# The first self attention of a decoder: its order of steps, its layer norm and its weight loads

### What is the reference?

```python
def _layernorm(x, axis=-1, eps=1e-05):
    m = jnp.mean(x, axis=axis, keepdims=True)
    v = jnp.var(x, axis=axis, keepdims=True)
    return (x - m) / jnp.sqrt(v + eps)

def _L0_attn_ref(x, W_Q, b_Q, W_K, b_K, W_V, b_V, W_O, b_O):
    Q = jnp.einsum('btd,hkd->bthk', x, W_Q) + b_Q      # 16 heads of 64
    K = jnp.einsum('btd,hkd->bthk', x, W_K) + b_K
    V = jnp.einsum('btd,hkd->bthk', x, W_V) + b_V
    d_head = W_Q.shape[1]
    scores = jnp.einsum('bqhk,bshk->bhqs', Q, K) / jnp.sqrt(jnp.asarray(d_head, x.dtype))
    attn = jax.nn.softmax(scores, axis=-1)
    out_h = jnp.einsum('bhqs,bshk->bqhk', attn, V)
    return jnp.einsum('bqhk,hdk->bqd', out_h, W_O) + b_O

x = x + _L0_attn_ref(_layernorm(x, axis=-1), L0_attn_W_Q, ...)
x = x + _L0_xattn_ref(ctx_1024, _layernorm(x, axis=-1))      # context mixing, the next stage
```

### Which lines change?

Five semaphores replace three, so that the weights are waited for in three parts, and their issue is put in the order queries, keys, values, output. The norm's instructions stand inside the attention's block, with the second buffers of queries and keys as its scratch. TensorE's step becomes: turn, projections, mix, scores of the pair two ahead, values of the next pair, output projection. ScalarE and VectorE follow that order, and the mix has two buffers.

```diff
--- before.py
+++ after.py
@@ -263,7 +263,8 @@
     GB, GC = 4, 4 * S
     GROUPS, TILES = B // GB, 8
     SCORES, VALUES, TURN = 2, 4, 6
-    landed, pads_clear, banks_clear = (chip.sem("a0_" + k) for k in ("weights_landed", "pads_clear", "banks_clear"))
+    qk_landed, v_landed, out_landed, pads_clear, banks_clear = (
+        chip.sem("a0_" + k) for k in ("qk_landed", "v_landed", "out_landed", "pads_clear", "banks_clear"))
     made, kept_act, kept_dve = (chip.sem("a0_" + k) for k in ("made", "kept_act", "kept_dve"))
     scores_done, topped, shifted, exp_done, totalled, inverse_ready, probs_ready = (
         chip.sem("a0_" + k) for k in ("scores_done", "topped", "shifted", "exp_done", "totalled", "inverse_ready", "probs_ready"))
@@ -280,8 +281,10 @@
         q, k = ([sbuf("%s%d" % (n, u), [P, HJ, GC]) for u in range(2)] for n in "qk")
         v = [sbuf("v%d" % u, [P, 2, HJ * DH]) for u in range(2)]
         probs = [sbuf("probs%d" % u, [P, HJ, 2, SP]) for u in range(2)]
-        probs_t, mix = sbuf("probs_t", [P, HJ, P]), sbuf("mix", [P, HJ, GC])
+        probs_t, mix = sbuf("probs_t", [P, HJ, P]), [sbuf("mix%d" % u, [P, HJ, GC]) for u in range(2)]
         top, total, inverse = (sbuf(n, [P, 2, HJ]) for n in ("top", "total", "inverse"))
+        squares, roots = ([t[1].rearrange("p j c -> p (j c)")[:, CT * c:CT * c + CT] for c in range(CH)] for t in (q, k))
+        norm = Norm(chip, x, xn, True, squares, roots, (4, 5, 6, 7))
         scores = ps[:, SCORES:SCORES + 2, 0:CT].rearrange("p o (j s) -> p o j s", s=S)
 
         def by_parity(u):
@@ -310,9 +313,9 @@
 
         @block.sync
         def _(sp):
-            for dst, name in ((wq, "L0_attn_W_Q"), (wk, "L0_attn_W_K"), (wv, "L0_attn_W_V"), (wo, "L0_attn_W_O"),
-                              (bq, "L0_attn_b_Q"), (bk, "L0_attn_b_K"), (bv, "L0_attn_b_V"), (bo, "L0_attn_b_O")):
-                sp.dma_start(dst[:], chip.dram[name]).then_inc(landed, 16)
+            for dst, name, landed in ((wq, "W_Q", qk_landed), (bq, "b_Q", qk_landed), (wk, "W_K", qk_landed), (bk, "b_K", qk_landed),
+                                      (wv, "W_V", v_landed), (wo, "W_O", out_landed), (bv, "b_V", out_landed), (bo, "b_O", out_landed)):
+                sp.dma_start(dst[:], chip.dram["L0_attn_" + name]).then_inc(landed, 16)
             for r in range(RING):
                 load_context_pair(chip, sp, r, r, True)
                 load_context_pair(chip, sp, r, r, False)
@@ -322,7 +325,9 @@
             def project(g, t):
                 wait(pe, kept_act if t % 4 > 1 else kept_dve, kept_before(g, t))
                 if t % 4 == 1:
-                    wait(pe, added, g - 2 + t // 4)
+                    wait(pe, added, g - 2)
+                if t == 0 and g % 2 == 0:
+                    norm.wait_scaled(pe, max(g // 2, 1))
                 w = (wq, wk)[t // 4]
                 for half in range(2):
                     j = 2 * (t % 4) + half
@@ -382,29 +387,37 @@
 
             def project_out(g):
                 pe.wait_ge(mix_kept, 2 * g + 2)
-                pe.wait_ge(kept_dve, min(4 * (g + 2) + 2, 4 * GROUPS))
+                pe.wait_ge(kept_dve, min(4 * (g + 3), 4 * GROUPS))
                 wait(pe, added, g)
                 for r in range(HJ):
-                    mm = nc.tensor.matmul(ps[:, 1, 0:GC], wo[:, r, :], mix[:, r, :], start=(r == 0), stop=(r == HJ - 1))
+                    mm = nc.tensor.matmul(ps[:, 1, 0:GC], wo[:, r, :], mix[g % 2][:, r, :], start=(r == 0), stop=(r == HJ - 1))
                 mm.then_inc(projected, 1)
 
-            pe.wait_ge(landed, 8 * 16)
+            for c in range(CH):
+                norm.centre(pe, c)
+            for c in range(CH):
+                norm.power(pe, c)
+            pe.wait_ge(qk_landed, 4 * 16)
             for t in range(TILES):
                 project(0, t)
+            pe.wait_ge(out_landed, 3 * 16)
+            pe.wait_ge(v_landed, 16)
+            for c in range(CH):
+                norm.wait_scaled(pe, c)
             sum_biases()
-            for n in range(-1, NP_):
+            for n in range(-2, NP_):
                 if n >= 0:
                     turn(n)
-                if n + 1 < NP_:
-                    make_scores(n + 1)
-                if n > 0 and n % 2 == 0:
-                    project_out(n // 2 - 1)
                 for g, t in halves(n):
                     project(g, t)
                 if n >= 0:
                     mix_values(n)
-                if n + 1 < NP_:
+                if n + 2 < NP_:
+                    make_scores(n + 2)
+                if 0 <= n + 1 < NP_:
                     make_values(n + 1)
+                if n > 0 and n % 2 == 0:
+                    project_out(n // 2 - 1)
             project_out(GROUPS - 1)
 
         @block.scalar
@@ -432,22 +445,32 @@
                 wait(act, mixed, n - 1)
                 nc.scalar.copy(v[n % 2][:], ps[:, VALUES:VALUES + 2, :]).then_inc(v_kept, 1)
 
-            act.wait_ge(landed, 8 * 16)
+            nc.scalar.preload_act_table_set("natural_log")
+            for c in range(CH):
+                norm.square(act, c)
+            for c in range(CH):
+                norm.log(act, c)
+            for c in range(CH):
+                norm.inverse(act, c)
+            act.wait_ge(qk_landed, 4 * 16)
             for t in range(TILES):
                 if t % 4 < 2:
                     keep_made(0, t)
-            for n in range(-1, NP_):
+            for n in range(-2, NP_):
                 if n >= 0:
                     keep_turned(n)
                 for g, t in halves(n):
                     if t % 4 < 2:
                         keep_made(g, t)
-                if n + 1 < NP_:
-                    exponentials(n + 1)
+                if 0 <= n + 1 < NP_:
                     keep_values(n + 1)
+                if n + 2 < NP_:
+                    exponentials(n + 2)
 
         @block.gpsimd
         def _(pool):
+            for semaphore in chip.used_sems:
+                pool.sem_clear(semaphore)
             for u in range(2):
                 last = nc.gpsimd.memset(probs[u][:], 0.0)
             last.then_inc(pads_clear, 1)
@@ -482,9 +505,9 @@
 
             def keep_mix(n):
                 dve.wait_ge(mixed, n + 1)
-                wait(dve, projected, n // 2)
+                wait(dve, projected, n // 2 - 1)
                 first = 2 * S * (n % 2)
-                nc.vector.tensor_copy(mix.rearrange("p (o jj) c -> p o jj c", o=2)[:, :, :, first:first + 2 * S],
+                nc.vector.tensor_copy(mix[n // 2 % 2].rearrange("p (o jj) c -> p o jj c", o=2)[:, :, :, first:first + 2 * S],
                                       ps[:, TURN:TURN + 2, 0:CT].rearrange("p o (jj c) -> p o jj c", c=2 * S)).then_inc(mix_kept, 1)
 
             def add(g):
@@ -493,26 +516,31 @@
                 nc.vector.scalar_tensor_tensor(rows, ps[:, 1, 0:GC].rearrange("p (b s) -> p b s", s=S), bo_sum[:, 0:1], rows,
                                                ALU.add, ALU.add).then_inc(added, 1)
 
+            for c in range(CH):
+                norm.scale(dve, c)
+            for c in range(CH):
+                norm.wait_scaled(dve, c)
             nc.vector.memset(ps[:, SCORES:SCORES + 2, :], 0.0).then_inc(banks_clear, 1)
-            dve.wait_ge(landed, 8 * 16)
+            dve.wait_ge(qk_landed, 4 * 16)
             for t in range(TILES):
                 if t % 4 > 1:
                     keep_made(0, t)
+            dve.wait_ge(out_landed, 3 * 16)
             dve.wait_ge(bias_done, 1)
             nc.vector.tensor_tensor(bo_sum[:], ps[:, VALUES, 0:1], bo[:], ALU.add).then_inc(bias_ready, 1)
-            for n in range(-1, NP_):
-                if n + 1 < NP_:
-                    shift(n + 1)
-                if n > 0 and n % 2 == 0:
-                    add(n // 2 - 1)
+            for n in range(-2, NP_):
                 for g, t in halves(n):
                     if t % 4 > 1:
                         keep_made(g, t)
-                if n + 1 < NP_:
-                    add_up(n + 1)
                 if n >= 0:
                     keep_mix(n)
+                if n + 2 < NP_:
+                    shift(n + 2)
+                    add_up(n + 2)
+                if n > 0 and n % 2 == 0:
+                    add(n // 2 - 1)
             add(GROUPS - 1)
+    chip.release()
 
 
 def context_mixing(chip):
@@ -2496,7 +2524,7 @@
 
 CROSS = [lambda chip: cross_attention(chip, 1, DX ** -0.5), lambda chip: cross_attention(chip, 2, P ** -0.5), lambda chip: cross_attention(chip, 3, DX ** -0.5)]
 STAGES = [coupled_twist, gated_recurrence, CROSS[0], mixture_1, linear_attention_2, CROSS[1], mixture_2, rotary_attention_3, CROSS[2], mixture_3]
-NORMALISING = CROSS
+NORMALISING = CROSS + [self_attention_0]
 
 
 def more_layouts(a, d):
@@ -2638,7 +2666,8 @@
         with ExitStack() as early:
             open_context_ring(chip, early)
             for stage in (self_attention_0, context_mixing):
```

(3 more changed lines are left out.)

### What does the profiler show before the change?

One profiled execution on the slowest core, in us unless ns is written; L12 is line 12 of the kernel. 1 busy time (PEld: TensorE's weight loads), 2 busy tenths in 40 slices (PEclk: granted clock), 3 DMA queues, 4 the chain that ended last, 5 costly groups with the idle time before them and its releaser, 6 DMA issues. The chain is left out here.

```text
span 4325.1 us, 109086 instructions
## 1 busy us (share of the span) xinstructions
PE 3697.0 (85%) x46030; PEld 2543.9 (59%) x46030; DVE 2564.7 (59%) x4438; ACT 2137.6 (49%) x2897; POOL 1578.7 (37%) x1845
## 2 busy tenths in 40 slices
PE   7986469999996977789999997988899999983698
PEld 5654137777774446557777773434367777761475
DVE  4523568777773445378777762345587777756543
ACT  3334447666663233256666663344366666651010
POOL 1100046776660000067666640003476766620000
PEclk9998779999997999999999997998899999995798
DMA  4062045566550520065565541100255566520575
GB/s 144 2 256 92 2 120 146 144 151 154 150 135 21 118 59 0 10 164 144 149 155 147 143 99 41 55 18 8 62 150 141 149 152 154 146 59 1 134 190 132
DMA packets 203358, 464.65 MB, mean 107 GB/s; under 512 B 87630, under 2 KB 94542, under 8 KB 202606
## 3 DMA queue, kind: packets, MB, share of 16 engines
q1 hardware_dynamic: 201486, 457.86, 40.7%
q10 hardware_dynamic: 1440, 0.52, 0.1%
HBM read 213.51 MB, written 1.72 MB: 50 GB/s over the span
## 5 line engine op out<-in xcount | busy, mean ns | idle before, releaser
L1388 DVE TENSOR_REDUCE x_bank_top<-ps 112x1 f32<-112x500 f32 x2304 | 1419.5, 672 | 517.1 <-PE ps L1129 510.6
L1256 ACT ACTIVATE x_probs_t<-ps 128x1344 f32<-128x1344 f32 x768 | 991.7, 1291 | 216.5 <-PE ps L1146 212.0
L1146 PEld LDWEIGHTS ps<-x_queries,x_keys 128*128 128x128 bf16 x9216 | 487.8, 98 | 336.4 <-issue 154.6
L1129 PE MATMUL ps<-x_keys,x_queries 96*112 96x500 bf16 x2304 | 632.0, 380 | 4.7 <-DVE x_bank_top L1388 3.7
L1146 PE MATMUL ps<-x_queries,x_keys 128*128 128x112 bf16 x9216 | 584.9, 213 | 43.1 <-ACT x_probs_t L1256 36.6
L1159 PE MATMUL ps<-x_probs_t,x_values 128*32 128x112 f32 x18432 | 490.7, 263 | 4.1 <-ACT x_probs_t L1256 4.1
L1159 PEld LDWEIGHTS ps<-x_probs_t,x_values 128*32 128x32 f32 x18432 | 444.1, 111 | 68.5 <-issue 63.5
L1328 POOL TENSOR_TENSOR x_key_part<-x_key_whole,x_nothing 128x500 bf16<-128x500 f32 x279 | 348.6, 1250 | 272.0 <-ACT x_key_whole L1243 272.0
L1332 POOL TENSOR_TENSOR x_key_part<-x_key_left,x_nothing 128x500 bf16<-128x500 f32 x279 | 351.5, 1260 | 21.9
L1117 PE MATMUL ps<-x_wv,x_ctx_t 128*128 128x128 f32 (+1 forms) x2304 | 330.4, 287 | 4.9 <-ACT x_key_whole L1243 2.6
L1334 POOL TENSOR_TENSOR x_key_part<-x_key_left,x_key_part 128x500 bf16<-128x500 f32 x279 | 321.5, 1152 | 21.9
(11 more groups left out here) (448 smaller groups left out, 4645.9 us busy)
## 6 DMA issues: line engine op xcount, KB each, us to landing
x_keys<-x_key_part SPq DMA_DIRECT2D x1152, 192.0 KB, 3.7
x_ctx_t<-in_ctx_t SPq DMA_DIRECT2D x96, 750.0 KB, 5.9
cm_ctx_n<-in_ctx_n SPq DMA_DIRECT2D x32, 768.0 KB, 7.9
cm_ctx_t<-in_ctx_t SPq DMA_DIRECT2D x32, 750.0 KB, 9.3
e_share<-m_weight_scratch SPq DMA_DIRECT2D x32, 490.0 KB
e_spread_out<-m_slot_scratch SPq DMA_DIRECT2D x32, 490.0 KB
x_queries<-x_query_part SPq DMA_DIRECT2D x558, 28.0 KB, 2.7
e_share<-m_weight_rows SPq DMA_DIRECT2D x32, 448.0 KB, 5.8
```

The source lines that it names most:

```text
L1129: nc.tensor.matmul(ps[0:RW, n, 0:KB], queries[i // 2 % 2][0:TALL, p, i % 2, :], keys[i % 2][0:TALL, p, KB * n:KB * n + KB], start=True, st ...
L1146: mm = nc.tensor.matmul(ps[:, TURNED + c // VC, RW * (c % VC):RW * (c % VC) + RW], keys[i % 2][:, p, KT * c:KT * c + KT], queries[i // 2 % ...
L1256: nc.scalar.activation(probs_t[PROBS[p]].rearrange("k (n c) r -> k n (c r)", c=VC), ps[:, TURNED:TURNED + VR, 0:VC * RW], ACT.Exp, scale=s ...
L1388: nc.vector.tensor_reduce(bank_top[0:RW, p, n:n + 1], ps[0:RW, n, 0:KB], AX_X, ALU.max).then_inc(topped, 1)
```

### How fast was the old version?

| | us |
|---|---|
| median of 3 runs | 4326.99 (4317.15 to 4335.58) |
| profiled execution | 4326.83, span 4325.1 |
| TensorE busy, whole span | 3697.0 (85%) |
| TensorE busy, 0 to 24 us / 24 to 47 us | 7.76 / 14.11 |
| TensorE busy, 95 to 120, 120 to 145, 145 to 170 us | 23.50 of 25 each |
| granted clock, 24 to 47 us / 47 to 195 us | 0.69 / 1.00 of full speed |
| last pass of the output projection starts | 223.6 |

### Faster or slower?

Run time stayed within half a per cent, down by 0.47%.

| | before | after |
|---|---|---|
| median of 12 runs, us | 4322.02 (4308.54 to 4344.56) | 4303.62 (4292.83 to 4311.01) |
| ratio | | 0.9953, 95% interval 0.9936 to 0.9969 |
| profiled execution / span, us | 4326.83 / 4325.1 | 4307.68 / 4305.9 |
| first projection starts, us | 32.77 | 23.77 |
| turn of pair 0 / pair 12 starts | 52.34 / 181.44 | 44.58 / 170.60 |

The kernel is 0.47% faster (0.31 to 0.64%), which by this ratio is 20 us of 4327, 13 to 28 by the interval; the two medians lie 18.4 us apart. In the two traces 16.23 us of the span's 19.2 lie in the changed stage; the other 3.0 lie behind it, in code that the change leaves alone.

A forecast was written before the change was run, and what follows sets the result against it. TensorE was taken to set the pace, so only its idle time and first matmul's start could be won. Start -11, steps -2, tail -2.5, filling +0.5 sum to -15 us: 4312 us, range 4302 to 4323.

The forecast's parts named there:

- first projection starts: Start of the stage: weights issued some 13 us earlier land under the norm; first projection near 22.7 us, 10.1 us earlier.
- no difference: Whole kernel: time within 0.5%, given 0.7; faster by over 0.5% had 0.24, slower 0.06.
- warmer TensorE in the first projections: First sixteen projection passes: after a pause of some 4 us, perhaps half of 2 us comes back.
- filling, to the turn of pair 0: Filling of the pipeline in the changed stage: costs +0.5 us.
- steps 0 to 12: Usual steps: of about 9.7 us of waits 2 are won, as 1.1 us of new waiting comes 7 times.
- tail, turn of pair 12 to the next norm: Last steps, without projections: turn, copy and mix in a row, 1.1 us each, three times, against some 7 before: -2.5.
- The start: Start of the stage: earlier first projection and faster first passes, together -11 us.

### Why was the prediction nearly right in the stage and wrong as a forecast of no difference?

The kernel became faster by some 20 us (ratio 0.9953, 0.9936 to 0.9969), 16.2 of them seen in the changed stage, where 15 had been forecast, with 4312 us as the time and 0.7 for a change within 0.5%. What the change gains has two causes, each shown by a run of its own. The start is one: with the early weights and the norm in the block alone the next stage began 10.8 us earlier (ratio 0.9965, 0.9945 to 0.9984). The order of the step is the other: alone it gave 8.9 us (0.9977, 0.9958 to 0.9996). Together they give 16.2 and not 19.7, as each alone also recovers part of the half-speed passes at the end of the stage.

A step works on one of 16 pairs of batch rows, 0 to 15, and starts with the turn, TensorE's transposition of the pair's scaled probabilities.

| term of the sum | forecast, us | between the two traces, us |
|---|---|---|
| first projection starts | -10.1 | -9.00 |
| warmer TensorE in the first projections | -1 | none |
| filling, to the turn of pair 0 | +0.5 | +1.24 |
| steps 0 to 12 | -2 | -3.08 |
| tail, turn of pair 12 to the next norm | -2.5 | -5.39 |
| sum | -15 | -16.23 |

- **The start.** The forecast let the projection wait only for the second of four scalings, and so it did: 3.89 us after the norm's last pass. That second scaling ended 1.1 us later than reckoned, 0.6 of it since the norm itself began later (11.71 us against 11.12) and 0.4 since its first passes took longer (5.16 against 4.75). The forecast also gave 1 us to a warmer TensorE, and that step failed: after a pause of 3.9 us the first sixteen passes took 5.95 us, after 13.9 us they took 5.88. A shorter pause gave nothing back.
- **The filling.** Reckoned at 0.5 us, it cost 1.24: the scores of one more pair (1.0 us) come before the first turn, and a wait of 2.29 us for ScalarE's keeps stands where 1.90 us for the scaled probabilities stood.
- **The usual steps.** The forecast said that the wait for the scaled probabilities (0.69 us a step) goes and that a wait for ScalarE's line of values copy, exponential, turned copy and keeps (the copies of projected tiles from PSUM) comes, 1.1 us in each of 7 steps that have no output projection to cover it. It came, 1.01 us, eight times, and in five of the other steps TensorE also waits 0.28. With the exponential done for half of the columns, 0.37 us shorter, the long wait was 0.37 us shorter too, which shows the cause. The recorded waits are then as large as before (1.29 us a pair against 1.38), and yet a pair takes 20.81 us instead of 22.05: the passes of turn, mix, scores and projections follow each other more closely, for which no run isolates a reason. That gain the sum did not have. Gaps in which the profile names no other engine, 0.9 to 1.05 us long in three steps, took about 3.5 us of it back.
- **The tail, the mis-sized step.** In the last steps the forecast set three waits of 1.1 us for the copy of the turned probabilities against some 7 us of waits before, and put down -2.5. These figures alone give -3.7; the -2.5 comes out if the wait of 1.2 us ahead of the last output projection, which both kernels have, is added. From the turn of pair 12 to the next norm it measured -5.39, by another path. The waits up to the last output projection fell by 0.5 us only, from 6.7 to 6.2, and one of the three was 1.84. The sum had put the clock at nothing, and it gave 2.9: before, passes at reduced clock cost 4.5 us more than at full speed, after, 1.6. The last 2.0 us are the scores of one pair (1.0), which had moved out of the tail into the filling, and passes that stand closer.
- **The clock behind it.** In the kernel before TensorE idled 3.22 us near the end of the stage, and the granted clock went from 1.00 to 0.74 and 0.61 in the two stretches that followed (200 to 204, 204 to 210 us), which is 2.4 GHz giving way to 1.2 for a part of them. With spare matmuls in the idle times of this tail the turn, the scores and the two output projections all ran at full speed, and the next stage began 4.8 us earlier although nothing else was changed. The Trainium skill (TensorE: Matmul & The Clock Gate, Part 1: The HAM clock gate) says that half rate is the resting state and that recent activity lifts it; the traces here agree, 1.97 us against 1.09 for the same eight passes. How much of the 2.9 us the order earns stays open. In four traces with the new order such passes cost 1.4 to 1.7 us, at changing places of the tail (one group of values in one trace, the last output projection in another, 4.98 us instead of 3.29); with the old order they cost 4.5 and 4.4 us in two traces, but 1.4 with the new start, although its waits at the tail were the same.
- **What was no part of the gain.** The output projection at the end of the step. Put back ahead of the projections, with all else of the change kept, it moved the 1.01 us wait from one step to its neighbour, and the next stage began at 203.8 us, not later than the 208.6 of the whole change (one trace). The gain of the order lies in what was kept, the scores two steps ahead and the second mix buffer, which were not tried apart; the wait that went, for the scaled probabilities, is the one that earlier scores serve.
- **The likeliest case.** A gain of 15 us is 0.35% and was put down as the middle of "no difference". The measured one clears zero, with 0.5% inside its interval. With a sum of separate gains, of which the earlier first projection alone was forecast at 10.1 us and measured 9.0, "no difference" was the wrong name for the likeliest case, and the tail's missing 2.9 us made that plainer. The time of 4312 us is 8.4 us too high for two reasons: 5.0 us are its base, 4327 us from three launches where twelve gave 4322.0, and 3.4 us the gain, 18.4 us between the medians instead of 15.
- **Left open.** Of 19.2 us between the two spans 3.0 lie behind the changed stage. The same untouched stages took 4084 us with the new order alone, 4095 with the start alone and 4106 with the spare matmuls, and 4119 in a second trace of the kernel before, on another chip; so those 3 us are not put down to the change. What makes the gaps of 1 us was not tried.

### What carries over to other kernels?

Price an idle time of TensorE twice: the wait, and the passes behind it at half clock; at the drain of this pipeline, where the waits grew, 4.5 us of slow passes came on top of 6.7 us of waits. When a producer is moved a step ahead, list what now stands in line on the engines that feed TensorE between its turn and its keeps: the wait you remove may be replaced by one of the same size. A small certain gain at the start (weights issued a block earlier) is worth reading off as the difference of two start times, before any pipeline argument.

### What did the runs show of the hardware that was not expected?

- After 3.9 us of pause the first sixteen passes of the projection were as slow (5.95 us) as after 13.9 us (5.88), in executions whose norm had just run at full speed. Over eight traces they took 5.14 to 6.00 us after the short pause and 5.06 to 6.02 after the long one.
- Two idle times of 1.10 and 1.18 us within 3.6 us were followed by an output projection of 4.96 us in one trace of the kernel before and 4.93 in another, of 4.98 with the output projection put back and 4.70 with half of the exponential, and of 3.29 in the kernel with the start alone, with the order alone and in the kernel after. The same waits do not always cost the clock.
- In the faster order gaps of about 1 us stand inside a run of 64x56 scores, with "issue" as their releaser, where the slower order had none. They keep to places of the program: from one gap to the next it is 505 and 506 matmul passes, and in the trace with half of the exponential the last two stand behind the same passes as in the kernel after, 0.33 and 0.78 us long. The Trainium skill (Runtime: NRT & Kernel Launch, Instruction fetch mechanics) says that instructions stream in by blocks while the engine runs; no run here shows whether these gaps are that.
